# Attention and the second expert block by token halves, with part of the first half's work inside the last scan stage

### What is the reference?

```python
# x: (16, 64, 128) = 1024 tokens; ctx_512: (16, 64, 64)
x = _layernorm(x + _L1_attn_ref(...))   # 4 Mamba layers h, then h @ Wout + bout
x = _layernorm(x + _L1_xattn_ref(x, ctx_512, Wq, Wkv, Wo))
x = _layernorm(x + _L1_ffn_ref(x, Wg, bg, W1, b1, W2, b2))
...
def _L1_xattn_ref(x, z, Wq, Wkv, Wo):          # 16 heads of 8
    Q = (x @ Wq.T).reshape(B, xN, NUM_HEADS, HEAD_DIM)
    KV = (z @ Wkv.T).reshape(B, zN, 2, NUM_HEADS, HEAD_DIM)
    attn = jax.nn.softmax(jnp.einsum('bqhd,bkhd->bhqk', Q, K) * SCALE, axis=-1)
    O = jnp.einsum('bhqk,bkhd->bqhd', attn, V).reshape(B, xN, DIM)
    return O @ Wo.T
...
def _L1_ffn_ref(x, Wg, bg, W1, b1, W2, b2):    # 8 experts, every one on every token
    scores = jax.nn.softmax(xt @ Wg + bg, axis=-1)
    topk_probs, topk_idx = jax.lax.top_k(scores, 2)
    h = jax.nn.gelu(jnp.einsum('nd,edh->enh', xt, W1) + b1[:, None, :], approximate=False)
    eo = jnp.einsum('enh,ehd->end', h, W2) + b2[:, None, :]
    return jnp.einsum('nk,nkd->nd', topk_probs, selected(eo, topk_idx))
```

### What was edited?

The closing projection, LayerNorm 3 and the query of half 0 are put into the steps of the last scan stage, and with them the head masks that ended it (ScalarE and GpSimd do theirs in the stage, VectorE keeps two behind it). Key and value work moves by some steps, the values use one PSUM bank, and the products G of the stage's second half go round four buffers instead of eight. Half 1's projection, LayerNorm and query stand between the first three pairs of attention; Wo and LayerNorm 4 of half 0 between the last pairs; those of half 1 inside the expert steps. The router runs once for each half, with four logit blocks, half-width operations and a gate row set of its own.

```diff
-GATES_FIRST = 12
+GATES_FIRST = 9
 GATE_AT = {max(GATES_FIRST + E, E * FC + 2): E for E in range(2 * NE)}
 
 
-ROWS_AT = FC
-
-KV_POOL, KV_VEC, K_PE, K_ACT = 3, 4, 5, 6
-V_PE, V_ACT = (7, 9, 11, 13), (8, 10, 12, 14)
+WO1_AT, CENTRE1_AT, VARIANCE1_AT, ROWS0_AT, LOGITS1_AT, ROWS1_AT = 0, 2, 4, 6, 10, 20
+SQUARE1_BEHIND, RSQRT1_BEHIND, EXP1_BEHIND = 2, 4, 11
+
+
+KV_POOL, KV_VEC, K_PE, K_ACT = 3, 5, 1, 2
+V_PE, V_ACT = (5, 7, 9, 13), (6, 8, 10, 14)
+M_PE = {"wout": 6, "centre": 8, "variance": 11, "q": 14}
+M_VEC = {"resid": 7, "scale": 13}
+M_ACT = {"square": 9, "rsqrt": 12, "q": 15}
+KEYS_ACT = {3: (0,), 4: (1,), 5: (2,), 6: (3,), 7: (4,), 8: (5,), 9: (6,), 10: (7,), 11: (13,), 12: (14,), 13: (15,)}
+KEYS_POOL = {11: 10, 13: 11}
...
+        def g_slot(s, n):
+            return n % 4 if s == STAGES - 1 and n >= G_RING else n % G_RING
+
+        def g_free(s, n):
+            return T(s, n) - (4 if s == STAGES - 1 and n >= G_RING + 4 else G_RING) + 1
...
+                    if kv and n == M_PE["wout"]:
+                        pe.wait_ge(vec_fin, fin_step(s - 1, "resid"))
+                        mm(WK[1], wout1[:, 0:P], half(X, 0), start=True, stop=True).then_inc(m_out, 1)
+                    if kv and n == M_PE["centre"]:
+                        pe.wait_ge(m_res, 1)
+                        mm(WK[1], centre_w, R0, start=True, stop=True).then_inc(ln_xc, 1)
+                    if kv and n == M_PE["variance"]:
+                        pe.wait_ge(at_vb, 6)
+                        ln_variance(3, 0, WK[0])
+                    if kv and n == M_PE["q"]:
+                        pe.wait_ge(ln_out, 7)
+                        mm(WK[1], wqkvo[:, 0:P], half(X, 0), start=True, stop=True).then_inc(at_proj, 1)
...
+            def router_logits(h):
+
+                pe.wait_ge(ln_out, 9 + h)
+                for j in range(HALF_PAIRS * h, HALF_PAIRS * (h + 1)):
                     last = mm(bank[:, 6, j * NE:(j + 1) * NE], X[:, j * P:(j + 1) * P], gw[:, NE:2 * NE], start=True, stop=True)
                 last.then_inc(rt_logits, 1)
+
+            def gate_rows(h):
+
+                pe.wait_ge(rt_vec, RT_STEPS * (h + 1))
+                wait(pe, rt_gates, GATE_STEPS * h)
+                for j in range(HALF_PAIRS):
+                    k = HALF_PAIRS * h + j
+                    last = nc.tensor.transpose(bank[0:NE, 7, j * P:(j + 1) * P], rt_g[:, k * NE:(k + 1) * NE], ident)
+                last.then_inc(rt_rows, 1)
...
+                        if u == CHUNKS:
+                            pe.wait_ge(ln_out, 10)
...
-                    if u == ROWS_AT:
-
-                        pe.wait_ge(rt_vec, RT_STEPS)
-                        for j in range(PAIRS):
-                            b, o = divmod(j, 4)
-                            last = nc.tensor.transpose(bank[0:NE, 6 + b, o * P:(o + 1) * P], rt_g[:, j * NE:(j + 1) * NE], ident)
-                        last.then_inc(rt_rows, 1)
+                    if u == WO1_AT:
+                        pe.wait_ge(at_otc, PAIRS)
+                        mm(bank[:, 2], wqkvo[:, 3 * P:4 * P], half(OT, 1), start=True, stop=True).then_inc(at_out, 1)
+                    if u == CENTRE1_AT:
+                        ln_centre(4, 1, R, (at_res, 2), bank[:, 5])
+                    if u == VARIANCE1_AT:
+                        ln_variance(4, 1, bank[:, 2])
+                    if u == LOGITS1_AT:
+                        router_logits(1)
+                    if u == ROWS0_AT:
+                        gate_rows(0)
+                    if u == ROWS1_AT:
+                        gate_rows(1)
...
+                        if E == 2 and c == 0:
+                            pe.wait_ge(ln_out, 10)
...
-            mm(DBU[:, 0], wout1[:, 0:P], half(X, 0), start=True, stop=True).then_inc(m_out, 1)
+            pe.wait_ge(at_evac, 3)
+            out_proj(STAGES - 1, 1)
             pe.wait_ge(at_vb, 8)
-            out_proj(STAGES - 1, 1)
-            pe.wait_ge(vec_fin, fin_step(STAGES - 1, "resid"))
-            mm(DBU[:, 1], wout1[:, 0:P], half(X, 1), start=True, stop=True).then_inc(m_out, 1)
-            layer_norm(3, R, [(m_res, 1), (m_res, 2)])
-
-
-            for h in range(2):
-                pe.wait_ge(ln_out, 7 + h)
-                mm(bank[:, 6 + h], wqkvo[:, 0:P], half(X, h), start=True, stop=True).then_inc(at_proj, 1)
-            pe.wait_ge(at_vb, 8)
-            pe.wait_ge(at_evac, 4)
             pe.wait_ge(at_ke, HEADS)
...
-            for p in range(PAIRS + 3):
-                if p < PAIRS:
-                    scores(p)
-                if 2 <= p <= PAIRS + 1:
-                    values(p - 2)
-                if 1 <= p <= PAIRS:
-                    turn(p - 1)
-                if p >= 3:
-                    back(p - 3)
-            pe.wait_ge(at_otc, PAIRS)
-            for h in range(2):
-                mm(bank[:, h], wqkvo[:, 3 * P:4 * P], half(OT, h), start=True, stop=True).then_inc(at_out, 1)
-            layer_norm(4, R, [(at_res, 1), (at_res, 2)])
-
-
-            mlp(9, ld_ff1)
+            scores(0)
+            pe.wait_ge(vec_fin, fin_step(STAGES - 1, "resid"))
+            mm(WK[0], wout1[:, 0:P], half(X, 1), start=True, stop=True).then_inc(m_out, 1)
+            scores(1)
+            ln_centre(3, 1, R, (m_res, 2))
+            turn(0)
+            ln_variance(3, 1, WK[0])
+            scores(2)
+            turn(1)
+            pe.wait_ge(ln_out, 8)
+            mm(WK[0], wqkvo[:, 0:P], half(X, 1), start=True, stop=True).then_inc(at_proj, 1)
+            values(0)
+            for p in range(3, PAIRS):
+                if p == PAIRS // 2:
+                    pe.wait_ge(at_evac, 4)
+                scores(p)
+                values(p - 2)
+                turn(p - 1)
+                back(p - 3)
+
+            pe.wait_ge(at_otc, PAIRS // 2)
+            pe.wait_ge(at_sub, PAIRS - 1)
+            mm(bank[:, 0], wqkvo[:, 3 * P:4 * P], half(OT, 0), start=True, stop=True).then_inc(at_out, 1)
+            values(PAIRS - 2)
+            turn(PAIRS - 1)
+            back(PAIRS - 3)
+            ln_centre(4, 0, R, (at_res, 1), bank[:, 1])
+            values(PAIRS - 1)
+            back(PAIRS - 2)
+            ln_variance(4, 0, bank[:, 0])
+            back(PAIRS - 1)
+
+
+            mlp(ld_ff1)
...
-                    if kv and K_ACT < n <= K_ACT + len(KE_ACT[0]):
-                        keys(KE_ACT[0][n - K_ACT - 1:n - K_ACT])
+                    if kv and n == M_ACT["square"]:
+                        ln_square(3, 0, WK[1])
+                    if kv and n == M_ACT["rsqrt"]:
+                        ln_rsqrt(3, 0, WK[0])
+                    if kv and n in KEYS_ACT:
+                        keys(KEYS_ACT[n])
+                    if kv and n == M_ACT["q"]:
+                        act.wait_ge(at_proj, 3)
+                        A(QT[0], WK[1], ACT.Identity).then_inc(at_evac, 1)
...
+                    if u == SQUARE1_BEHIND:
+                        ln_square(4, 1, bank[:, 5])
+                    if u == RSQRT1_BEHIND:
+                        log_exp_tables()
+                        ln_rsqrt(4, 1, bank[:, 2])
+                    if u == EXP1_BEHIND:
+                        router_exp(1)
...
-            keys(KE_ACT[1])
-            layer_norm(3)
-
-            for h in range(2):
-                act.wait_ge(at_proj, 3 + h)
-                A(half(QT, h), bank[:, 6 + h], ACT.Identity).then_inc(at_evac, 1)
+            keys(KE_LAST)
...
+            soft(0)
+            ln_square(3, 1)
+            turned(0)
+            soft(1)
+            ln_rsqrt(3, 1, WK[0])
+            turned(1)
+            act.wait_ge(at_proj, 4)
+            A(QT[1], WK[0], ACT.Identity).then_inc(at_evac, 1)
+            soft(2)
+            for p in range(3, PAIRS):
+                turned(p - 1)
+                back(p - 3)
+                soft(p)
+            turned(PAIRS - 1)
+            back(PAIRS - 3)
+            ln_square(4, 0, bank[:, 1])
+            back(PAIRS - 2)
+            ln_rsqrt(4, 0, bank[:, 0])
+            back(PAIRS - 1)
...
+                    if kv and n == M_VEC["resid"]:
+                        out_resid(0, R0, WK[1])
+                    if kv and n == M_VEC["scale"]:
+                        ln_scale(3, 0, WK[1])
...
+                if meanwhile is not None:
+                    meanwhile()
...
+            def split_gates(h):
+
+                vec.wait_ge(rt_rows, h + 1)
+                g, res = half(grow, h), half(g_res[0:NE], h)
+                parts = [half(g_parts[32 * i:32 * i + NE], h) for i in range(3)]
+                gate_step(V.tensor_copy(g, bank[0:NE, 7]))
+                gate_step(V.tensor_copy(parts[0], g))
+                gate_step(V.tensor_tensor(res, g, parts[0], ALU.subtract))
+                gate_step(V.tensor_copy(parts[1], res))
+                gate_step(V.tensor_tensor(parts[2], res, parts[1], ALU.subtract))
...
+                    if E == 1:
+                        router(2, 1)
+                    if E == 3:
```

(161 more changed lines are left out.)

13 lines of the change are left out of this document (1 added, 12 removed).

### Where does the old version spend its time?

One profiled execution on the slowest core, in us unless ns is written; L12 is line 12 of the kernel. 1 busy time (PEld: TensorE's weight loads), 2 busy tenths in 40 slices (PEclk: granted clock), 3 DMA queues, 4 the chain that ended last, 5 costly groups with the idle time before them and its releaser, 6 DMA issues.

```text
span 986.8 us, 7949 instructions
## 1 busy us (share of the span) xinstructions
PE 833.5 (84%) x2330; PEld 369.7 (37%) x2330; DVE 671.8 (68%) x818; ACT 560.9 (57%) x892; POOL 487.1 (49%) x215
## 2 busy tenths in 40 slices
PE   6488769997999497998979797897978779799997
PEld 2133223444673142333323242333333237444442
DVE  0599996433401789989998999999989746342212
ACT  3787461001235787776878687677866634344444
POOL 1587763000000688978798887988788600000000
PEclk9799879997999798998999899899979999799999
DMA  6455330500000455554545455444454320000000
GB/s 229 141 171 178 112 116 25 206 1 11 1 1 3 165 186 172 161 144 148 177 165 161 151 181 174 158 152 160 142 159 128 109 116 2 1 1 0 1 0 21
DMA packets 52266, 106.77 MB, mean 108 GB/s; under 512 B 6432, under 2 KB 6560, under 8 KB 51456
## 3 DMA queue, kind: packets, MB, share of 16 engines
q1 hardware_dynamic: 51648, 104.23, 32.3%
q10 hardware_dynamic: 576, 2.04, 0.5%
HBM read 105.07 MB, written 1.18 MB: 108 GB/s over the span
## 4 chain that ended last, share of the span: by engine, by line
PE 36%; issue 18%; POOL 16%; DVE 15%; ACT 10%; DMA 4%; SPq 0%; POOLq 0%; DVEq 0%; ACTq 0%
DVE arena L1246 8%; POOL KE_mid L1551 7%; PE bank L789 6%; POOL arena L1551 6%; PE bank L811 6%; DVE bank L1239 3%; PE bank L631 3%; DMA ffw<-stored_rows 3%; PE bank L626 3%; ACT ffw L957 2%; POOL DBS L1558 2%; PE bank L673 2%; PE bank L465 2%; PE bank L847 2%; PE bank L720 1%
## 5 line engine op out<-in xcount | busy, mean ns | idle before, releaser
L1246 DVE TENSOR_TENSOR_SCAN arena<-ffw,bank 128x512 f32<-128x512 f32 x320 | 370.5, 1201 | 22.7 <-ACT bank L974 19.6
L1551 POOL TENSOR_TENSOR arena<-arena,ffw 128x1024 f32<-128x1024 f32 x80 | 188.2, 2359 | 71.9 <-DVE arena L1246 71.7
L957 ACT ACTIVATE ffw<-arena,negA 128x504 f32<-128x504 f32 x320 | 206.9, 702 | 22.5 <-DVE arena L1246 22.3
L1551 POOL TENSOR_TENSOR KE_mid<-arena,ffw 128x1024 f32<-128x1024 f32 x80 | 188.2, 2364 | 43.3 <-DVE arena L1246 43.1
L1239 DVE TENSOR_TENSOR bank<-arena,bank 128x512 f32<-128x512 f32 x260 | 164.9, 679 | 35.3 <-ACT bank L967 35.3
L495 PE MATMUL bank<-KE_mid,const 128*128 128x512 f32 x320 | 155.0, 623 | 26.9 <-POOL KE_mid L1551 26.9
L495 PE MATMUL bank<-arena,const 128*128 128x512 f32 x320 | 159.6, 642 | 21.4 <-POOL arena L1551 21.3
L967 ACT ACTIVATE bank<-ffw 128x512 f32<-128x512 f32 x130 | 76.9, 592 | 74.5 <-DVE bank L1239 37.8
L495 PEld LDWEIGHTS bank<-arena,const 128*128 128x128 f32 x320 | 64.2, 206 | 112.6 <-issue 74.0
L495 PEld LDWEIGHTS bank<-KE_mid,const 128*128 128x128 f32 x320 | 59.8, 196 | 118.1 <-issue 64.1
L465 PE MATMUL bank<-arena,wconv 128*128 128x512 f32 (+3 forms) x160 | 71.5, 599 | 9.9 <-DVE arena L1230 5.0
(11 more groups left out here) (189 smaller groups left out, 966.7 us busy)
## 6 DMA issues: line engine op xcount, KB each, us to landing
ffw<-stored_rows SPq DMA_DIRECT2D x320, 256.0 KB, 3.6
ffw<-in_w SPq DMA_DIRECT2D x4, 2048.0 KB, 11.5
wconv<-in_conv_w SPq DMA_DIRECT2D x5, 512.0 KB, 4.9
late<-in_late SPq DMA_DIRECT2D x10, 256.0 KB, 4.0
early<-in_early ACTq DMA_DIRECT2D x4, 499.0 KB, 5.7
pio<-in_pin SPq DMA_DIRECT2D x1, 1024.0 KB, 10.2
pio<-in_pout SPq DMA_DIRECT2D x1, 1024.0 KB, 12.0
stored_rows<-rows SPq DMA_DIRECT2D x10, 64.0 KB, 2.9
```

The source lines that it names most:

```text
L957: last = A(o, d, ACT.Exp, scale=negA[h][:, c * NST + n:c * NST + n + 1])
L1246: V.tensor_tensor_scan(H[n % H_RING][:, c], DA[:, n % DA_RING, c], DBU[:, c], 0.0, ALU.mult, ALU.add).then_inc(scan_done, 1)
L1551: G_.tensor_tensor(G[n % G_RING], H[n % H_RING], CS[n % ROW_RING].unsqueeze(1).broadcast_to([P, CH, HALF]), ALU.mult).then_inc(g_ready, 1)
```

### How long did it take before?

| | us |
|---|---|
| median of 3 runs | 990.9 (988.42 to 991.39) |
| the profiled execution | 988.62, span 986.8, mean granted TensorE clock 0.932 |
| busy: PE, DVE, ACT, POOL | 833.5, 671.8, 560.9, 487.1 |

### What did the forecast say?

It took serial chains around attention, then TensorE's pace in the expert block (about 1.72 us a step), as the bound. -17 + 9.6 was given as -7.5, perhaps -9 with a higher clock: 982.5 us, between 975 and 989.

### What happened to the run time?

The kernel now needs 1.7% less time.

The kernel after takes 973.4 us (median of 4, 973.25 to 973.91) against 991.12 us (988.42 to 991.39): ratio 0.9828, 95% interval 0.9811 to 0.9846. The two profiled executions took 973.25 and 988.62 us, with spans of 971.5 and 986.8 us. In 14 later runs beside the experiments the kernel before had a median of 989.47 us (986.27 to 993.24), which puts the gain at 16.1 us.

The account below looks back on a forecast made before the run.

Parts of the forecast that it names:

- the charge for the expert block: Expert block: three half-width matmuls, four logits and a second set of waits 3.6 us, plus ScalarE's absences; 9.6 together.
- First score 4.85 us after the start of the last sum: Scan stage to attention: first score at 789.5 instead of 802.70, waiting for gating, two keys and key count; 13 us gained.
- 8 us given back in attention: Attention: 3.5 us for the other half's four matmuls in the first three pairs, 4.5 us at the end.
- The last scan stage loses nothing to 2 us: Last scan stage: more on ScalarE, VectorE and GpSimd, mostly in idle time, one wait fewer; nothing to +2 us.
- The expert block takes 9.6 us longer: Expert block: 3.6 us of added work and waits, TensorE stalls of about 3 and 2, router's waits 1.
- the router's waits: Expert block: waits of the router, put at 1 us of the 9.6.
- the 5 us term: Expert block: ScalarE leaves Gelu twice, two table loads each, stalling TensorE by about 3 and 2 us.
- ScalarE's table load at 1.28 us: Expert block: each of the two table loads per ScalarE absence from Gelu takes 1.28 us.
- 1.5 us for a higher clock: Whole kernel: shorter idle stretches at a higher clock turn the sum of -7.5 us into perhaps -9.
- The forecast's slow case: Last scan stage falls behind (+6), expert block waits at each insertion (+15, not 6): about 996 us; slower: chance 0.07.
- The terms of the sum: Whole kernel: 17 us gained up to the expert block's start, 9.6 lost in scan stage and expert block; given as -7.5.

### Why was the prediction right in direction and too small?

It forecast 982.5 us, between 975 and 989; the kernel took 973.4 us, 17.7 us under the kernel before (16.1 against the median of 14 later runs of that kernel) instead of some 8. The mechanism held: two gaps close, and part of the gain is given back in attention and in the expert block. The step that failed is the charge for the expert block.

- **Main cause: two stretches went in which the engines worked one behind the other with nothing of the next stage beside them.** From the last sum of the scan to the first score it was 18.05 us and is 4.78; from the last copy of attention to the first expert matmul it was 12.69 and is 0.33. With the first of these changes alone the kernel took 982.8 us, with the second alone 985.8, against 989.5 for the kernel before. TensorE does the same work (2,330 matmul records in both). It was busy for 13.23 us of the first gap and 10.20 of the second; that work now runs beside other work.
- **First score 4.85 us after the start of the last sum: right.** 4.78 was measured. With two head masks put back behind the stage on GpSimd it was 6.95. VectorE's two masks take 3.58 us beside GpSimd's and 1.41 alone; GpSimd's two take 4.19 us beside them and 1.9 each inside the stage. The Trainium skill, "SBUF — State Buffer", section "Who interferes with whom", says that a VectorE instruction in a two-port mode, which `tensor_scalar` can enter, and a GpSimd instruction shut each other out for a whole instruction; the longer time on VectorE agrees with it, though the trace does not show the mode.
- **8 us given back in attention: close in sum, off in its parts.** Up to the first score of the last pair it cost 4.2 (3.5 forecast), from there to the last copy 3.0 (4.5 forecast), 7.2 together.
- **The last scan stage loses nothing to 2 us: wrong.** It gained 1.0 (53.00 to 51.99 us), and 2.0 in two other profiled kernels with the same stage. Before, VectorE waited 2.53 us for the output projection and 1.36 for GpSimd's clearing of the value tile; after, 1.55 and none. In the stage ScalarE is busy for 39.0 us instead of 36.8 and GpSimd for 45.5 instead of 41.8: the added work lies in time in which they were idle.
- **The expert block takes 9.6 us longer: wrong, and the largest miss.** It took 5.5 longer (116.66, now 122.18). The forecast charged each of ScalarE's two absences against a single step's 1.03 us of idle time, which gave stalls of 3 and 2 us for the table loads, and 1 us for the router's waits. In the trace ScalarE is away for 3.96 and 3.32 us and TensorE stands still for 0.71 and 1.16, and nowhere else in the block: 1.9 us, not 6. In the first absence TensorE goes through four half-width products that are already fed, 0.86 us each, and four transposes; ScalarE then runs two Gelus back to back. With Identity instead of Ln and Exp there, so that nothing is loaded (half 1's reciprocal root and router exponent are left out), the block shortened by 2.6 us: that is the size of the 5 us term. The matmuls moved into the block were forecast at 3.6; three half-width products at 0.86 and four logits at 0.8 in all make 3.4. With the waits of 1.9 this is 5.3 of the 5.5.
- **ScalarE's table load at 1.28 us: right.** A Gelu begins 1.30 us after the load before it starts (853.15 to 854.45). The Trainium skill, "ScalarE: Activation LUTs", section "What ACT_TABLE_LOAD costs", gives about 1.28 us and another 1.38 for a drain, 2.66 in all for each switch; the first agrees with this trace, the second is not seen in it: the load at 850.49 follows a Gelu that started at 849.78 and ran 0.69 us. The measurement decides.
- **1.5 us for a higher clock: right in kind, small in size.** The granted clock was 0.91 in the first gap and 0.77 in the second; an estimate from these, (1 - 0.91) x 18.05 and (1 - 0.77) x 12.69, is 1.6 and 2.9 us at most. They are part of the 25.6 us by which the gaps shrank. No run closes the gaps with the clock held, so the share stays an estimate.
- **The forecast's slow case** was put at about 996 us; its own terms (17 gained, 3.6, 15 and 6 lost, on 991) give 998.6. It did not come.
- **How the miss adds up.** The terms of the sum gave 7.4. The profiled spans differ by 15.3: 4.1 more from the expert block, 1.4 more up to its start, 1.0 from the stage, and 1.4 that arise ahead of the last stage, in unchanged code. The kernel before ran 988.62 us in its profile against a median of 991.12 in the first four runs, so 17.7 between the medians is more than the traces show. The changed stretch itself gives 13.9 of it. What sets the other parts stays open.

### What carries over to other kernels?

Where a stage ends in a serial chain over two halves of the data, start the next stage on the first half and put the second half's chain into it: here gaps shorter by 25.6 us cost 12.7 us of extra time in attention and expert block. Count an inserted stall of a feeding engine against all steps already buffered and the idle time of the steps behind it, not against that of one step. A high busy share does not show that a stretch is well used: TensorE was busy for 10.20 of 12.69 us in a gap that could be closed almost whole. Time the parts alone too, and look at the clock before adding them up.

### What did the runs show of the hardware?

- Where the granted clock falls at the end of attention differs between kernels with the same instructions there. With only the first gap closed it stood at 0.58 and 0.50 over the last two pairs, after a stretch of 5 us with TensorE busy for 3.87, and cost 3.1 us. In the kernel before TensorE was busy for 4.01 and then 3.85 of 5 us there, and the clock stayed at 1.00 until these pairs were nearly done and fell to 0.64 behind them. In the kernel after it fell to 0.68 only in the first 5 us of the expert block. One profile of each kernel shows this; why the fall comes earlier or later is not settled.
- The unchanged code ahead of the last stage ended anywhere from 727.11 to 732.53 us over six profiled kernels, 5.4 us apart, more than some of the parts measured here. The mean granted clock up to there does not order them alone: 0.94 in the earliest, but 0.93 in the latest and 0.92 in the kernel before, which ended at 731.65. Parts of a kernel are better compared over their own stretch than over the span.
